# Last stage of a three-stage kernel: the query stack of every pair of batch elements copied in two halves of heads, ahead of the pair's other transfers

## The diff under test

The stack of every pair is copied in two halves of heads (heads 0 to 7, heads 8 to 15), each in 16 transfers of half the size. The first half waits for two of the four query projections, the second for all four. Both are now issued ahead of the pair's store and load. The scores of step 0 and 1 (heads 0 to 7 of the first tile) need the first half, those from step 2 on the second.

```diff
-    q_stacked_first = sem("q_stacked_first_heads")
+    q_stacked_first = Signal(sem("q_stacked_first_heads"), 1, 16 * 16)
...
-            q_stack(0, slice(0, KC // 2), q_stacked_first)
-            sp.wait_ge(q_low.sem, q_low.at(0, KC))
-            q_stack(0, slice(KC // 2, KC), q_stacked.sem)
-
-        def q_stack_next(i):
-
+            q_stack_halves(0)
+
+        def q_stack_halves(i):
+            sp.wait_ge(q_low.sem, q_low.at(i, KC // 2))
+
+            sp.wait_ge(s_sum.sem, s_sum.at(i - 1, 0))
+            q_stack(i, slice(0, KC // 2), q_stacked_first.sem)
             sp.wait_ge(q_low.sem, q_low.at(i, KC))
-            sp.wait_ge(s_sum.sem, s_sum.at(i - 1, 0))
-            q_stack(i, slice(0, KC), q_stacked.sem)
+            q_stack(i, slice(KC // 2, KC), q_stacked.sem)
...
             for i in range(PAIRS):
+                if i + 1 < PAIRS:
+                    q_stack_halves(i + 1)
                 if i:
                     store(i - 1, 2)
                     if i + 3 == PAIRS - 1:
                         ended["stored"](sp)
                     if i + 3 < PAIRS:
                         load_h(i + 3)
-                if i + 1 < PAIRS:
-                    q_stack_next(i + 1)
                 store(i, 0)
                 store(i, 1)
...
                 pe.wait_ge(kt_out.sem, kt_out.at(i, 1))
-                if i == 0:
-                    pe.wait_ge(q_stacked_first, 256)
-                else:
-                    pe.wait_ge(q_stacked.sem, q_stacked.at(i, 1))
-            if g == 2:
-                pe.wait_ge(q_stacked.sem, q_stacked.at(0, 1))
+                pe.wait_ge(q_stacked_first.sem, q_stacked_first.at(i, 1))
+            if n == 2:
+                pe.wait_ge(q_stacked.sem, q_stacked.at(i, 1))
```

More of the change, by code:

```diff
@@ L1700, in sync @@
     def sync(sp):
-        for s in (*h_in, *stored, q_stacked, v_stored, v_spread):
+        for s in (*h_in, *stored, q_stacked_first, q_stacked, v_stored, v_spread):
             s.prime(sp)
@@ L1733, in q_stack_first @@
             sp.wait_ge(half_ready, 3)
-            sp.wait_ge(q_low.sem, q_low.at(0, KC // 2))
-            q_stack(0, slice(0, KC // 2), q_stacked_first)
-            sp.wait_ge(q_low.sem, q_low.at(0, KC))
-            q_stack(0, slice(KC // 2, KC), q_stacked.sem)
-        def q_stack_next(i):
+            q_stack_halves(0)
[3 more added lines that the diff above has]
+            q_stack(i, slice(0, KC // 2), q_stacked_first.sem)
             sp.wait_ge(q_low.sem, q_low.at(i, KC))
-            sp.wait_ge(s_sum.sem, s_sum.at(i - 1, 0))
-            q_stack(i, slice(0, KC), q_stacked.sem)
+            q_stack(i, slice(KC // 2, KC), q_stacked.sem)
         def spread_v(i):
```

## The program it belongs to

```python
gating = jax.nn.softmax(x @ W_gate.T, axis=-1)
idx = jnp.argmax(gating, axis=-1)
indicator = jax.nn.one_hot(idx, H, dtype=gating.dtype)
...
q, k, v = jnp.split(x @ W_qkv.T, 3, axis=-1)
k_shared = jnp.einsum('bth,bthd->btd', indicator, k)
v_shared = jnp.einsum('bth,bthd->btd', gating_top1, v)
att = jnp.einsum('bhqd,bkd->bhqk', q, k_shared) * (1.0 / math.sqrt(hd))
att = jnp.where(causal[None, None, :, :], att, -jnp.inf)
att = jax.nn.softmax(att, axis=-1)
y = jnp.einsum('bhqk,bkd->bhqd', att, v_shared)
```

## The kernel as it stood

| | |
|---|---|
| time, median of 3 runs | 1240.72 us (1240.02 to 1241.21) |
| profiled execution, span | 1239.8 us |
| last stage, first scores to the end | 865.7 to 1239.8 us |
| PE busy | 1143.3 us (92%) |
| DVE busy | 794.4 us (64%) |
| ACT busy | 539.2 us (43%) |
| POOL busy | 517.8 us (42%) |
| mean granted TensorE clock | 0.985 of full speed |
| chain of work that ended last | PE 74%, DVE 14%, ACT 5%, issue 4%, DMA 1% |

### One profiled run, no edit

One profiled execution on the slowest core, in us unless ns is written; L12 is line 12 of the kernel. 1 busy time (PEld: TensorE's weight loads), 2 busy tenths in 40 slices (PEclk: granted clock), 3 DMA queues, 4 the chain that ended last, 5 costly groups with the idle time before them and its releaser, 6 DMA issues.

```text
span 1239.8 us, 24168 instructions
## 1 busy us (share of the span) xinstructions
PE 1143.3 (92%) x8880; PEld 952.7 (77%) x8880; DVE 794.4 (64%) x1547; ACT 539.2 (43%) x1713; POOL 517.8 (42%) x714
## 2 busy tenths in 40 slices
PE   1689999999999999979999999989999999999995
PEld 1567888788787888758788888778888878778875
DVE  7898867768678553155566454643767767667664
ACT  6334334443344422243444333232655555555654
POOL 3577766766667672043333232322222232132131
PEclk9989999999999999989999999999999999999996
DMA  6022222222222222697775554515517357266161
GB/s 277 26 94 94 85 110 101 104 110 86 111 95 109 103 102 85 233 300 197 219 214 191 163 150 143 153 51 128 112 41 171 73 113 150 58 145 127 46 134 41
DMA packets 67557, 156.45 MB, mean 126 GB/s; under 512 B 12784, under 2 KB 30320, under 8 KB 65904
## 3 DMA queue, kind: packets, MB, share of 16 engines
q1 hardware_dynamic: 67440, 154.91, 42.6%
HBM read 68.50 MB, written 57.02 MB: 101 GB/s over the span
## 4 chain that ended last, share of the span: by engine, by line
PE 74%; DVE 14%; ACT 5%; issue 4%; DMA 1%; POOL 1%; DVEq 0%; SPq 0%; POOLq 0%; ACTq 0%
PE psum L823 23%; PE psum L2213 11%; PE psum L1377 10%; PE psum L2204 6%; PE psum L2268 4%; PE psum L2256 3%; PE psum L798 2%; PE psum L1333 2%; PE psum L1354 1%; PE psum L2251 1%; PE psum L1318 1%; PE psum L1362 1%; DVE turn L520 1%; PE psum L2248 1%; DVE y_low L1219 1%
## 5 line engine op out<-in xcount | busy, mean ns | idle before, releaser
L1846 ACT ACTIVATE probs<-psum,row_max 128x128 f32<-128x128 f32 (+1 forms) x384 | 142.9, 386 | 66.3 <-DVE row_max L2009 64.1
L1119 ACT ACTIVATE square_scratch<-psum 128x128 f32<-128x128 f32 x192 | 51.0, 278 | 145.6 <-PE psum L1355 145.6
L2142 POOL TENSOR_TENSOR h_rows<-h_rows,y_normed 128x512 f32<-128x512 f32 x24 | 30.8, 1284 | 177.7 <-DVE y_normed L2026 177.7
L2120 POOL TENSOR_TENSOR picked_rows<-picked_rows 128x768 f32<-128x768 f32 (+1 forms) x64 | 61.5, 960 | 96.1 <-DVE picked_rows L1991 92.3
L2009 DVE TENSOR_REDUCE row_max<-psum 128x2 f32<-128x384 f32 (+1 forms) x128 | 76.8, 601 | 37.8 <-PE psum L2258 24.3
L753 POOL TENSOR_TENSOR stage<-stage 128x512 f32<-128x512 f32 x48 | 81.1, 1710 | 37.5 <-DVE stage L629 37.5
L1295 POOL TENSOR_TENSOR rr<-ss,consts_r 128x3 f32<-128x3 f32 x64 | 14.9, 232 | 190.1 <-ACT square_scratch L1119 185.4
L1377 PE MATMUL psum<-wo_high,y_high 128*128 128x512 f32 x192 | 79.2, 413 | 0.8 <-issue 0.8
L1201 DVE SCALAR_TENSOR_TENSOR s_t<-psum,consts_r 128x384 f32<-128x384 f32 (+1 forms) x128 | 55.7, 478 | 37.9 <-PE psum L1333 32.3
L1846 ACT ACTIVATION_READ_ACCUMULATOR probs<-psum,row_max 128x1 f32 x384 | 79.2, 206 | 0.0
L798 PE MATMUL psum<-m,basis 128*128 128x64 f32 x384 | 48.5, 282 | 33.1 <-DVE basis L280 27.4
(11 more groups left out here) (275 smaller groups left out, 3458.9 us busy)
## 6 DMA issues: line engine op xcount, KB each, us to landing
qk<-stage SPq DMA_DIRECT2D x24, 512.0 KB, 2.6
v<-stage SPq DMA_DIRECT2D x24, 512.0 KB, 2.6
g<-gate_rows SPq DMA_DIRECT2D x24, 512.0 KB, 2.6
qk_rows<-qk SPq DMA_DIRECT2D x16, 512.0 KB, 7.0
q_stack_odd<-q_t_high SPq DMA_DIRECT2D x32, 224.0 KB
q_stack_odd<-q_t_low SPq DMA_DIRECT2D x32, 224.0 KB
h_tok<-h_rows SPq DMA_DIRECT2D x24, 256.0 KB, 2.0
q_stack_even<-q_t_high SPq DMA_DIRECT2D x24, 224.0 KB
```

Of the source, the lines that this page charges most:

```text
L1119: last = nc.scalar.activation(sqs[:, h % 2, t], psum[:, OB[h % 3], t * RV:(t + 1) * RV], ACT.Square, accum_out=ss[:, h % 2, t:t + 1])
L1846: last = nc.scalar.activation(pr[:, g % 2, c], psum[:, s_bank(g), c], ACT.Exp, bias=mx[:, g % 3, x:x + 1], accum_out=dsum[:, t, h:h + 1])
L2120: return G.tensor_tensor(sel[:, x, :, 0:n], sel[:, x, :, 0:n], sel[:, x, :, n:2 * n], ALU.add)
```

## Timing with the edit

| | before | after |
|---|---|---|
| time, median of 6 runs, us | 1240.97 (1240.0 to 1241.73) | 1235.47 (1233.16 to 1237.02) |
| profiled execution, span, us | 1239.8 | 1235.1 |
| PE busy | 1143.3 us (92%) | 1146.2 us (93%) |
| first scores of the last stage, us | 865.77 | 868.72 |
| from the second pair's opening to the seventh's, us | 242.46 (909.71 to 1152.17) | 236.75 (912.69 to 1149.44) |

A forecast was written before the change was run, and what follows sets the result against it. The prediction took TensorE to set the last stage's pace, apart from four waits for the query stack. Removing their 4.9 us from 1240.7 us gave 1235.8 us, range 1234.0 to 1238.4.

The forecast's parts named there:

- The reading of a nameless wait: Before the mask matmul opening a pair's scores, last stage: four idle times, 4.9 us together, are the query stack's landing.
- The size: Last stage: all four waits go, nothing replaces them, TensorE carries the gain to the end: 1240.7 - 4.9 = 1235.8 us.
- The issue and the landing: Query stack: first half starts 13 us earlier, 32 halves issue in about 21 us, landing some 7 us after the last.
- The danger that was named: SyncE held by store, load, doubled issues: shared values' spread late, about 1 us in 6 pairs, near 1244 us; slower: 0.02.

## Afterwards

### Why the prediction was right, and where it was not exact

**The main cause.** In the kernel before, TensorE waited four times for the query stack to land, 4.95 us together (0.96, 1.22, 1.70 and 1.07 us), each time where the load of rows three pairs ahead stood in front of the stack in SyncE's order. The change took these waits away: it issued the stack of such a pair 33.0 us ahead of the pair's opening instead of 21.7 us. Moving the load alone behind the whole stack took the kernel to 1236.05 us (ratio to before 0.9942), moving the whole stack to the front without halves to 1234.56 us (0.9935), and the change itself to 1235.47 us (0.9955): the same gain within the intervals. In the profiled executions it is the five distances between the openings of the second to the seventh pair that shrank, from 242.46 to 236.75 us.

**The reading of a nameless wait.** The prediction took a wait for which the profile has no name ("issue"), in front of the mask matmul that opens a pair, for the landing of the stack, on the ground that the DMA share died down just as TensorE went on. That held: with the stack put still later in the order all seven openings waited, 26.1 us together, and with two half stacks in the old place, both awaited, the profile itself named the stack as what ended 20.3 us of waits (2.7 us of them at the first pair, whose split wait was taken away too).

**The size.** The prediction added the four waits to 4.9 us and said that TensorE would carry them to the end: 1235.8 us against the measured 1235.47, a gain of 5.5 us where 4.9 were forecast. The five distances fell by 5.71 us, 0.76 us more than the waits; each distance with a wait at its end had been 0.1 to 0.2 us longer than wait and undisturbed distance (47.35 us) together, and why is not shown. The span fell by only 4.7 us, and the other terms lie outside of the change: the last stage began 2.95 us later, after work that is the same in both kernels, and from the last opening taken (the seventh pair's) to the end it took 1.97 us less. That these two nearly cancel is chance. The tail goes with the granted clock, and so does about half of the late start; windows of 700 to 800 us and of the tail, first after, then before:

```profile
700.00:800.00 100.00, 97.30 (x658) 79.76 (x658) 53.36 (x138) 35.33 (x162) 30.78 (x87) 0.98 0.54 160
...
1192.00:1235.00 43.00, 29.06 (x629) 24.37 (x627) 24.51 (x47) 23.48 (x110) 9.22 (x9) 0.84 0.12 34
```

```profile
700.00:800.00 100.00, 97.29 (x669) 79.56 (x670) 54.99 (x142) 35.44 (x164) 31.78 (x88) 1.00 0.54 156
...
1195.00:1240.00 45.00, 30.73 (x627) 25.83 (x625) 24.42 (x46) 23.49 (x110) 9.21 (x9) 0.77 0.12 35
```

The third column from the right is the clock: 0.98 against 1.00 ahead of the last stage, 0.84 against 0.77 in the tail. From 658 to 795 us the kernel after fell back by 1.5 us; three other of the kernels run had 0.98 in that window and fell back by 1.5 to 1.6 us there, and the place of the other three, with 1.00, moved by 0.1 us. Of the late start 1.3 us were there by 69 us already, and their cause stays open: the clock from 40 to 120 us was 0.91 against 0.96, but two other kernels with 0.91 there were not late at 69 us. The first scores of the last stage began at 865.8 to 869.1 us in the six kernels whose first pair did not wait for its stack, though nothing ahead of them had been changed. So one profiled span against another gave 4.7 us, while the medians gave 5.5; the waits alone would not have been seen in a comparison of two spans as well as in the distances between like instructions.

**The issue and the landing.** The first half was issued 13 us earlier relative to the moment when TensorE was ready, as forecast. The last half transfer was out 22.7 us after the first, against an estimate of 21. The step that missed by more is the landing: the prediction let it lag 7 us behind the last issue, as it had with whole transfers behind a load. With halves the engines keep up with SyncE (DMA share 0.78 against 1.08 with whole transfers), and with two half stacks in the old place, both awaited, the last one had landed 2.1 us after its issue. The step had slack, so it cost nothing.

**What the change did not need.** The prediction argued with place and halves together. The runs take them apart. The place alone gives the whole gain (1234.56 us, ratio 0.9935), and so do halves in the old place if the first scores wait for the first half only (1235.61 us, ratio 0.9939). Halves in the old place with a wait for both cost 22 us (1264.09 us), because 32 half transfers took 23.3 us to issue where 16 whole ones took 14.7. With the place changed, the split wait adds nothing in the second to eighth pair: without it none of them waited at its opening. That kernel took 1238.5 us (ratio 0.9975), as its first pair, which has the split wait in the kernel before, lost it too and waited 2.30 us; this made it 1.6 us longer, and the rest of its shortfall is not explained.

**The danger that was named.** Store and load behind the stack, and the doubled issues, might have made the spread of the shared values late. It came at almost the same place: the first transfer of that spread was issued 7.8 us behind a pair's opening, against 7.5 us before (1062.54 and 1063.70 us, openings at 1054.77 and 1056.17 us). SyncE has room: in the kernel after, its longest waits are for that spread's source, GpSimd's `v_shared`, 91.8 us in 8 times (93.1 us before):

```profile
SPq L1746 <- POOL v_shared L2136: 91.8, 8, 13.5
```

### What to carry to other kernels

In a queue that is issued in one order, put what the next stage waits for ahead of what nobody waits for soon; here that was a load which itself waited for a store to land. To find such a case, compare the distances between like instructions from one round to the next: rounds with the load were 1.1 to 1.9 us longer than the one without. In the old place, splitting the transfers paid only where TensorE waited for the part that it needed; with a wait for all parts it added issue time.

### What the hardware showed beyond that

An idle time of TensorE can cost more than itself. After idle times of 1.22 and 1.70 us at an opening, in the kernel before, the granted clock stayed at 1.00, and so it did after 2.68 us at the first pair of the kernel with two half stacks in the old place, both awaited. With the stack put later in the order, an idle time of 3.06 us was followed by nearly 7 us at 0.50 (1.2 GHz of 2.4), and the round behind it was 2.45 us longer than its work and its own wait. With seven waits of 3.06 to 4.50 us, 26.1 us together, the kernel took 1274.18 us: 31.8 us more than the kernel before, while the waits had grown by 21.1 us. The six rounds behind a wait were 11.0 us longer than their work and their own waits, which closes the account to within a microsecond. The Trainium skill, "TensorE: Matmul & The Clock Gate", section "HAM oscillation — how this bites in real kernels", describes a kernel whose every tile begins at the lower clock after a wait for data; the trace of that run agrees, with the clock at 0.50 in the 5 us behind the opening.

The other point is the pace of the two sizes. Copies from SBUF to SBUF of 224 KB each, 16 in a row, kept the transfer engines at a share of 1.05 to 1.09 and moved 205 to 228 GB/s (windows of 1032 to 1042 us with the whole stack moved to the front); SyncE took 0.82 to 0.98 us for an issue. Copies of 112 KB kept them at a share of 0.76 to 0.80 and 178 to 183 GB/s (windows of 1034 to 1040 us of the change), with 0.64 to 0.82 us for an issue. Halving the size did not halve the time of the issue, and the engines were less busy; what sets the time of one issue these runs do not show.
